# A perceiver block on one core: values behind the first half of the scores in a tile's second and third batch

**Trace summary.** How to read it: one execution, slowest core, us unless ns; L and a number is a source line. 1 busy time by engine, 2 the same in 40 slices (tenths; PEclk the granted TensorE clock), 3 DMA queues, 4 the chain that set the end, 5 groups by cost and what they waited for, 6 DMA issues and landing times. The chain is left out here.

```text
span 489.2 us, 11406 instructions
## 1 busy us (share of the span) xinstructions
PE 456.2 (93%) x3598; PEld 315.3 (64%) x3598; DVE 279.7 (57%) x1014; ACT 212.8 (43%) x592; POOL 188.6 (39%) x292
## 2 busy tenths in 40 slices
PE   8999999999999999999999999999879799999991
PEld 7777676686676676676677577565544366566661
DVE  4644444667667666866765867988845133333330
ACT  1266555554553554554355455534241233333330
POOL 5221043252344334434434415525452544444522
PEclk9899999999999999999899999999988999999997
DMA  8604604113511510611501013413443555555531
GB/s 260 216 23 126 223 25 151 45 35 53 152 32 32 150 54 21 161 39 36 158 24 45 21 45 97 131 46 119 55 108 33 171 131 130 130 136 133 131 75 21
DMA packets 37266, 46.16 MB, mean 94 GB/s; under 512 B 7928, under 2 KB 29440, under 8 KB 37232
## 3 DMA queue, kind: packets, MB, share of 16 engines
q1 hardware_dynamic: 31968, 39.55, 26.2%
q0 software_dynamic: 4928, 6.05, 8.0%
q10 hardware_dynamic: 336, 0.14, 0.2%
HBM read 39.78 MB, written 6.03 MB: 94 GB/s over the span
## 5 line engine op out<-in xcount | busy, mean ns | idle before, releaser
L1481 DVE CUSTOM_DVE_ANT_0 work<-bank,mask_add 128x257 f32<-128x257 f32 x128 | 49.6, 424 | 68.4 <-PE bank L823 68.0
L1311 ACT ACTIVATE work<-work,s_min 128x257 f32<-128x257 f32 x128 | 64.1, 502 | 35.9 <-DVE s_min L1481 35.8
L737 PE MATMUL bank<-arena,wk 128*128 128x256 f32 x256 | 65.7, 401 | 0.4 <-DMA arena<-in_ctxT 0.4
L751 PE MATMUL bank<-wv,arena 128*128 128x256 f32 x256 | 60.5, 379 | 0.0
L737 PEld LDWEIGHTS bank<-arena,wk 128*128 128x128 f32 x256 | 47.3, 195 | 11.0 <-issue 3.9
L751 PEld LDWEIGHTS bank<-wv,arena 128*128 128x128 f32 x256 | 48.8, 191 | 6.8 <-DMA wv<-in_wvT 0.2
L588 POOL DMA_INDIRECT out<-work,ids x23 | 36.6, 1591 | 42.6 <-ACT work L1242 32.5
L894 PE MATMUL bank<-arena,zeros 128*128 x92 | 45.4, 617 | 3.5 <-ACT zeros L1219 3.5
L567 POOL TENSOR_TENSOR spread<-same_query,p_inv 128x128 f32<-128x128 f32 x32 | 12.7, 398 | 87.3 <-DVE p_inv L1490 86.7
L1564 DVE TENSOR_TENSOR work<-bank,qT 128x512 f32<-128x512 f32 x23 | 15.9, 690 | 53.0 <-PE bank L894 53.0
L922 PE MATMUL bank<-arena,work 128*128 x184 | 43.9, 382 | 1.9 <-ACT work L1234 1.9
(11 more groups left out here) (227 smaller groups left out, 811.0 us busy)
## 6 DMA issues: line engine op xcount, KB each, us to landing
qT<-expert_bias SPq DMA_DIRECT2D x23, 512.0 KB, 3.7
arena<-in_ctxT SPq DMA_DIRECT2D x32, 256.0 KB, 2.8
arena<-in_gate_w SPq DMA_DIRECT2D x8, 512.0 KB, 5.8
arena<-in_up_w SPq DMA_DIRECT2D x8, 512.0 KB, 6.9
arena<-in_down_w SPq DMA_DIRECT2D x8, 512.0 KB, 7.9
x_all<-in_x SPq DMA_DIRECT2D x4, 256.0 KB, 5.3
expert_x<-xn SPq DMA_DIRECT2D x8, 128.0 KB, 1.8
out<-y SPq DMA_DIRECT2D x8, 128.0 KB, 1.8
```

Of the source, the lines that this page charges most:

```text
L737: ins = mm(bank[0][:, oc * KM:(oc + 1) * KM], wk[:, c, oc * P:(oc + 1) * P], ctx_b[j][:, c, :], start=(c == 0), stop=(c == DC - 1))
L751: ins = mm(bank[1][:, kt * D:(kt + 1) * D], ctx_b[j][:, c, kt * P:(kt + 1) * P], wv[:, c, :], start=(c == 0), stop=(c == DC - 1))
L1311: a.activation(p_exp[i][:, g, :], s_m[g][:, :], ACT.Exp, bias=s_min[:, g:g + 1], scale=-1.0, accum_out=p_sum[i][:, g:g + 1]).then_inc(exp_ ...
L1481: w.tensor_tensor_reduce(out=s_m[g][:, :], in0=bank[2 + g % 2][:, 0:K], in1=mask_add[:, :], scale=1.0, scalar=BIG, op0=ALU.add, op1=ALU.mi ...
```

**Timings so far.**

| | before |
|---|---|
| median of 3 runs | 490.82 us (490.47 to 491.85) |
| profiled execution | 490.99 us, span 489.2 us |
| TensorE busy | 456.2 us (93%) |
| VectorE busy | 279.7 us (57%) |
| ScalarE busy | 212.8 us (43%) |
| GpSimd busy | 188.6 us (39%) |

**Computes.**

```python
x = x + xattn(layernorm(x), ctx, ctx, mask)    # 16 heads of 16, 257 keys
x = x + attn(layernorm(x))                      # 8 heads, two softmaxes: att = a0 - dw * a1
x = x + ffn(layernorm(x))                       # 8 experts of 512, top 2
# in xattn, for each batch:
k_s = k @ wk.T + bk ; v_s = v @ wv.T + bv
score = where(mask == 0, -10000, q_s @ k_s.T * scale)
out = softmax(score) @ v_s
```

**Modification.** In batches 1 and 2 of a closing tile the values are formed after the first half of the scores, and ScalarE evacuates them after the first two exponentials. The self attention's value product goes from the end of batch 0 to a place between the keys and the scores of batch 1, and its evacuation follows that of the keys. The closing projection goes behind the second half of the scores in batch 1. The router's turned rows go behind the second half of the scores in batch 2, with their evacuation behind the last two exponentials, and the routing product goes behind the self attention's own values. ScalarE takes the self-attention exponentials after the keys of the next tile's first batch, and VectorE and GpSimd handle the new row statistics of tile t-1 before the root mean square of tile t-2.

```diff
 # TensorE (project is split into keys and values)
                     if not first(t * BT + j):
-                        project(t, j)
+                        keys(t, j)
+                    if j == 1 and close:
+                        close_weigh(t)
+                    if not (j in (1, 2) and close) and not first(t * BT + j):
+                        values(t, j)
                     if j == 3 and attend:
                         attend_scores(t)
                     if has_prev:
                         turn(pt, pj, 0)
                     scores(t, j, 0)
-                    if close:
+                    if j in (1, 2) and close:
+                        values(t, j)
+                    elif close:
                         pe.wait_ge(v_evac, t * BT + j + 1)
-                    if j == 1 and close:
-                        close_project(t)
...
-                    if j == 2 and close:
-                        turn_rows(place(t), xn2, xn2_ready, t - 1, x2T_ps)
                     if has_prev:
                         turn(pt, pj, 1)
...
                     scores(t, j, 1)
                     if j == 1 and attend:
                         attend_project(t)
+                    if j == 1 and close:
+                        pe.wait_ge(v_evac, t * BT + j + 1)
+                        close_project(t)
+                    if j == 2 and close:
+                        pe.wait_ge(v_evac, t * BT + j + 1)
+                        turn_rows(place(t), xn2, xn2_ready, t - 1, x2T_ps)
+                    if j == 2 and attend:
+                        attend_v(t)
                     if j == 2 and close:
                         close_route(t)
-                    if j == 2 and attend:
-                        attend_v(t)
...
                     if has_prev:
                         weigh(pt, pj)
-                    if j == 0 and close:
-                        close_weigh(t)
 # ScalarE
+                    if j == 0 and close:
+                        attend_exp(t - 1)
+                    if j == 1 and close:
+                        close_o1(t, bank[1])
...
+                    if not (j in (1, 2) and close):
+                        evacuate_values(b, i)
                     if j or not (isinstance(t, int) and t <= 0):
                         turn0(b)
+                    if j == 2 and attend and not close:
+                        attend_x1T(t)
+                    exp_scores(b, i, 0)
+                    exp_scores(b, i, 1)
+                    if j in (1, 2) and close:
+                        evacuate_values(b, i)
+                    if j == 2 and close:
+                        attend_x1T(t)
                     if j == 2 and attend:
-                        attend_x1T(t)
+                        attend_qk(t)
...
+                    exp_scores(b, i, 2)
+                    exp_scores(b, i, 3)
+                    if j == 2 and close:
+                        close_x2T(t, bank[1])
+                    if j == 2 and attend:
+                        attend_v(t)
 # VectorE, batch 1
-                    if j == 1 and close:
-                        close_ms(t, aside)
...
+                    if j == 1 and attend:
+                        attend_x1(t)
                     if j == 1 and close:
-                        close_x2(t, aside, x1b)
-                    if j == 1 and attend:
-                        attend_x1(t, x1b)
+                        close_ms(t, aside)
...
                     if j == 1 and attend:
                         attend_xn1(t)
                     if j == 1 and close:
+                        close_x2(t, aside, x1b)
+                    if j == 1 and attend:
+                        attend_x1b(x1b)
+                    if j == 1 and close:
                         close_xn2(t)
 # GpSimd: attend_rstd(t) goes ahead of close_rms(t) and close_rstd(t)
```

More of the change, by code:

```diff
@@ L652, in body @@
                         prepare_ahead(t, 1)
+                if attend:
+                    attend_rstd(t)
                 if close:
@@ L655, in body @@
                     close_rstd(t)
-                if attend:
-                    attend_rstd(t)
                 if cross:
@@ L728, in first, with keys @@
                 return isinstance(t, int) and t <= n
-            def project(t, j):
+            def keys(t, j):
                 b = t * BT + j
@@ L739, in project, with values @@
                 ins.then_inc(k_ps, 1)
+            def values(t, j):
+                b = t * BT + j
                 if first(b):
@@ L758, in _ @@
             pe.wait_ge(wk_in, 16)
-            project(0, 0)
+            keys(0, 0)
+            values(0, 0)
             pe.wait_ge(tail_in, 16)
@@ L1287, in attend_exp, with evacuate_values, exp_scores @@
                 a.activation(s1[:, :, :], s1[:, :, :], ACT.Exp).then_inc(exp1_done, 1)
+            def evacuate_values(b, i):
+                act.wait_ge(v_ps, b + 1)
+                a.copy(v[i][:, :, :], bank[1][:, :].rearrange("p (k d) -> p k d", k=KT)).then_inc(v_evac, 1)
+            def exp_scores(b, i, g):
+                act.wait_ge(s_masked, 4 * b + g + 1)
+                if g == 0 and not (isinstance(b, int) and b < 2):
+                    act.wait_ge(spread_ready, b - 1)
+                a.activation(p_exp[i][:, g, :], s_m[g][:, :], ACT.Exp, bias=s_min[:, g:g + 1], scale=-1.0,
+                             accum_out=p_sum[i][:, g:g + 1]).then_inc(exp_done, 1)
             def body(t, cross, attend, close):
@@ L1298, in body @@
                     ins.then_inc(k_evac, 1)
+                    if j == 0 and close:
+                        attend_exp(t - 1)
+                    if j == 1 and close:
+                        close_o1(t, bank[1])
                     if j == 3 and close:
                         close_lg_exp(t)
-                    act.wait_ge(v_ps, b + 1)
-                    a.copy(v[i][:, :, :], bank[1][:, :].rearrange("p (k d) -> p k d", k=KT)).then_inc(v_evac, 1)
+                    if not (j in (1, 2) and close):
+                        evacuate_values(b, i)
@@ new lines, in body @@
+                    if j == 2 and attend and not close:
[6 more added lines that the diff above has]
+                        attend_x1T(t)
+                    if j == 2 and attend:
+                        attend_qk(t)
+                    if j == 3 and is_last(t):
+                        block_rows(0)
@@ L1681, in close_y0, with attend_x1 @@
                 w.tensor_tensor(y0[:, :], aside[:, 0:D], x2[:, :], ALU.add).then_inc(y0_ready, 1)
-            def attend_x1(t, x1b):
+            def attend_x1(t):
                 dve.wait_ge(y_ps, t)
@@ L1687, in attend_x1, with attend_x1b @@
                 norm_stats(x1[:, :], stats, mv, var1_ready)
+            def attend_x1b(x1b):
                 w.tensor_tensor(x1b[:, :], x1[:, :], sbo_s[:, :], ALU.add)
@@ L1789, in _ @@
             block_hidden(0)
-            attend_x1(T, x1b_last)
+            attend_x1(T)
+            attend_x1b(x1b_last)
             read_count(1)
```

**Effect.** The edit cost 3.2% of the run time.

The kernel with the change takes 506.53 us (median; 505.07 to 507.83) beside 491.22 us for the kernel before: a ratio of 1.0318 over the runs, 95% interval 1.0287 to 1.0348 (the two medians alone give 1.0312), so it is 3.2% slower. The profiled execution took 507.83 us.

What follows compares the result with a forecast made beforehand. TensorE was taken to bound the attention tiles, so any new wait adds: 0.4 + 0.1 + 0.5 + 0.7 - 0.4 = 1.3 us a tile, 7.8 in six, 7 taken; forecast 498.0 us (490.0 to 502.0), slower by over 0.3% at 0.73.

Steps and rivals of the forecast that it cites:

- ScalarE and VectorE would catch up in part: Six closing tiles: these engines recover some of the added waiting, so 7 us is taken instead of 7.8.
- Six tiles alike: Closing tiles: each of the six loses the same 1.3 us, 7.8 us in all.
- the three right waits: Third batch, TensorE waiting on ScalarE's copies: keys 0.4 us, self attention's rows for the projection 0.5, router's rows 0.7.

**Why the prediction was right in direction and too small.**

The forecast was 498.0 us (490.0 to 502.0), slower; measured were 506.53 us beside 491.22, ratio 1.0318. The main cause is ScalarE's order in the third batch of the six closing tiles. The change put two copies that TensorE waits for behind exponentials. With these two copies alone put ahead of the exponentials, and the rest of the change kept, the kernel took 494.58 us (ratio 1.0069, 1.0033 to 1.0106): four fifths of the loss came back. Of the rest, the third batch's scores still waited 3.4 us in six tiles for the keys' evacuation.

The steps, one by one:

- The old wait for the transposed attention weights would go, 0.4 us a tile with the one for masked scores: right for the first, wrong for the second, which came to 0.8 us in all after the change and 0.6 before. From the first batch's keys to the third's a middle tile took 17.59 us after and 18.14 before, 0.55 less.
- The scores of the third batch would wait 0.4 us for the keys' evacuation: the wait was 0.57 us, and by the differences of starts it cost 0.64. Right in kind, too small.
- The second batch's values would wait 0.1 us for the evacuation of the self attention's product: no wait for it shows.
- The self attention's projection would start 0.5 us late, its rows being copied behind the exponentials and the values: the wait was 0.52 us in a middle tile, and by starts it cost 0.68. Close, a little small. With this copy alone ahead of the exponentials that wait was gone and the kernel took 501.96 us (ratio 1.0222, 1.0166 to 1.0278).
- The routing product would wait 0.7 us: it waited 0.91 (by starts 0.97), and 1.18 in the first closing tile. The copy came when forecast, 2.81 us from the scores' start to the product's (forecast 2.9), but the cover ended after 1.90 us, not 2.2: the turn of the router's rows started only 0.27 us ahead of the self attention's value product, where the forecast reckoned with the 0.60 of a turn twice as large. With this copy alone moved ahead of the last two exponentials the kernel took 498.96 us (ratio 1.0152, 1.0087 to 1.0218).
- ScalarE and VectorE would catch up in part, which took 0.8 us off the sum of six tiles: nothing was caught up. A middle tile went from 38.46 to 40.34 us, 1.9 and not 1.3.
- Six tiles alike, the sum of a middle tile taken six times: this is the step that failed outright. The last tile's third batch lost 6.17 us where a middle one lost 2.43. VectorE computes the first table of expert blocks there, 2.3 us, ahead of the masked scores. Before the change only the router's copy stood behind the exponentials of those scores, and the routing product did not wait for it; after it, the copy ahead of the projection did. TensorE stood for 2.96 us, and behind that the projection ran at a granted clock of 0.50, its two halves 1.87 us apart instead of 0.99. The waits make some 2.3 us of the surplus and the clock 1.5. With the router's copy alone moved ahead of its exponentials the same wait was 2.97 us, the clock behind it stayed at 1.00, and the batch took 13.87 us, so the clock's part need not come with the wait. With the table alone moved behind the masked scores, the wait was 0.62 us, the spacing 0.99 us, and the kernel took 503.76 us (ratio 1.0255, 1.0200 to 1.0310).

By the profiled runs the sum is: third batches +18.61 us, of which 3.8 is the last tile's surplus over a middle one; the other batches -0.35; ahead of the closing tiles 1.36 us less in this execution; together the 16.9 us between the spans. The forecast of 7 us fell short in two terms of like size: it had the three right waits at 1.6 us a tile where they cost 2.29, some 4 us in six tiles, and it had nothing for the last tile's surplus of 3.8.

ScalarE had time to spare (42% busy over the span), and it did not help: its list is in order, so a ready copy stood still behind an exponential that waited for VectorE. The Trainium skill, "TensorE: Matmul & The Clock Gate", under the heading on the array's architectural detail, says that ScalarE and VectorE queues are strictly first in, first out. The trace agrees: the router's rows were turned by 229.41 us, and their copy of 0.35 us began at 230.77, behind the two exponentials.

Putting back the third batch's old order on TensorE and ScalarE alone gave as much as the two copies: the kernel took 494.76 us (ratio 1.0063, 1.0040 to 1.0086). It did not reach the kernel before, because its values then waited 0.72 us for row statistics of the closing work, which end 2.56 us after the keys began and 0.60 before the change. So the values behind the scores do cover a wait, but one that the change itself had made.

**What to carry to other kernels.**

When the order of the busiest engine is changed, walk the lists of its helpers at the new places too: ask for each copy it needs what stands ahead of it on the helper, and what that waits for. A helper that is idle half the time can still hold up a ready copy by one item that waits. And check the tiles that differ, first and last, by themselves: work that was harmless where it stood may now be ahead of something that the critical engine needs.

**What the runs showed of the hardware that was not expected.**

In the last tile of the kernel after the granted clock fell to half behind 2.96 us of standing; that cost about 1.5 us on top of the wait itself (the projection took 3.50 us of TensorE's time from 311.20 to 314.70, against 1.98 in the middle tile). The Trainium skill, "TensorE: Matmul & The Clock Gate", Part 1, says that the throttled clock is the default and activity releases it; the row with the granted clock of 0.50 after the idle stretch agrees. It did not fall each time: with the router's copy alone moved, TensorE stood 2.97 us at the same place, and the granted clock of the projection behind it was 1.00.

It also fell with hardly any standing ahead. The keys of a tile's first batch come behind a wait of some 0.7 us for the gates, in five of the six closing tiles. In most of these they take 1.99 us; in the kernel before they took 3.68 once (at 233.92, granted clock 0.54), and in the kernel after 3.68 and 3.47 in two tiles. The windows view of the later one:

```profile
242.30:246.00 3.70, 3.70 (x10) 2.95 (x10) 3.08 (x7) 0.12 (x1) 2.05 (x2) 0.56 0.19 53
```

Each such stretch costs 1.5 to 1.7 us. In six of the seven profiled runs, that of the kernel before among them, the seventh of the eight tiles has one; five of the six runs of the kernel after and its variants have one in another closing tile, as well or instead. What picks the tile stays open. The kernel after has one stretch more than the kernel before, a small share of the loss; that they make part of the spread between executions is not shown.
